# A two-block cross-attention and expert kernel: one integer move placed first, five weight loads spread, and repeated products on TensorE near the last turn of rows

**Profile.** One profiled execution on the slowest core, in us unless ns is written; L12 is line 12 of the kernel. 1 busy time (PEld: TensorE's weight loads), 2 busy tenths in 40 slices (PEclk: granted clock), 3 DMA queues, 4 the chain that ended last, 5 costly groups with the idle time before them and its releaser, 6 DMA issues.

```text
span 680.7 us, 16790 instructions; the slowest of 8 cores (670.0 to 680.7 us)
## 1 busy us (share of the span) xinstructions
PE 636.0 (93%) x6742; PEld 477.7 (70%) x6742; DVE 447.3 (66%) x853; ACT 466.0 (68%) x621; POOL 516.4 (76%) x345
## 2 busy tenths in 40 slices
PE   5889999999999999999999969999999988789988
PEld 4447677777777677778766647787777677757877
DVE  5776766666656575655788726656667865799944
ACT  3497877777777765775877647757767877556642
POOL 6559889998898876996898768969888735568820
PEclk9989999999999999999999979999999999869998
DMA  8569999999999998999999999999999992342000
GB/s 246 154 145 194 225 232 215 229 239 227 218 244 222 205 191 202 222 248 192 220 225 207 233 207 221 249 206 234 197 230 216 219 209 84 72 131 106 2 1 4
DMA packets 370477, 128.04 MB, mean 188 GB/s; under 512 B 354432, under 2 KB 360928, under 8 KB 370016
## 3 DMA queue, kind: packets, MB, share of 16 engines
q1 hardware_dynamic: 358304, 105.20, 82.5%
q10 hardware_dynamic: 12096, 21.77, 11.7%
HBM read 36.43 MB, written 0.11 MB: 54 GB/s over the span
## 4 chain that ended last, share of the span: by engine, by line
PE 69%; DVE 10%; issue 7%; POOL 5%; DMA 5%; ACT 2%; SPq 1%; DVEq 0%; POOLq 0%; ACTq 0%
PE ps L775 25%; PE ps L636 10%; PE ps L638 10%; PE ps L637 9%; PE ps L976 3%; DVE tile_score_maxima L1442 3%; PE ps L1021 2%; PE ps L954 2%; DMA W<-third_probabilities 1%; PE ps L787 1%; DMA W<-work 1%; PE ps L658 1%; POOL W L584 1%; PE ps L1060 1%; DVE work L1561 1%
## 5 line engine op out<-in xcount | busy, mean ns | idle before, releaser
L1442 DVE TENSOR_REDUCE tile_score_maxima<-ps 128x1 f32<-128x1500 f32 x112 | 192.5, 1718 | 145.7 <-PE ps L638 145.7
L775 PE MATMUL ps<-context_rows,W 128*128 128x128 bf16 (+1 forms) x2688 | 251.0, 220 | 9.7 <-DMA W<-work 6.0
L775 PEld LDWEIGHTS ps<-context_rows,W 128*128 128x128 bf16 (+1 forms) x2688 | 211.2, 96 | 17.1 <-issue 8.6
L775 PE MATMUL ps<-context_rows_low,W 128*128 128x128 bf16 x1344 | 165.4, 218 | 0.0
L1127 ACT ACTIVATE work<-ps,minus_maxima 128x1500 f32<-128x1500 f32 x75 | 113.3, 1511 | 65.6 <-DVE minus_maxima L1449 65.6
L584 POOL TENSOR_TENSOR work<-work 128x1500 bf16<-128x1500 f32 x38 | 116.1, 3055 | 38.8 <-ACT work L1137 28.9
L584 POOL TENSOR_TENSOR third_probabilities<-third_probabilities 128x1500 bf16<-128x1500 f32 x37 | 112.4, 3039 | 32.5 <-ACT third_probabilities L1137 30.5
L775 PEld LDWEIGHTS ps<-context_rows_low,W 128*128 128x128 bf16 x1344 | 130.2, 97 | 6.1 <-issue 1.4
L636 PE MATMUL ps<-context_T,queries_outputs 128*128 128x500 bf16 x336 | 129.4, 385 | 1.8 <-DVE rcol L1507 1.6
L638 PE MATMUL ps<-context_T,queries_outputs 128*128 128x500 bf16 x336 | 129.4, 385 | 0.0
L584 POOL TENSOR_TENSOR W<-work,x_rows 128x1500 bf16<-128x1500 f32 x37 | 112.7, 3046 | 19.9 <-ACT x_rows L1137 15.9
(11 more groups left out here) (277 smaller groups left out, 930.6 us busy)
## 6 DMA issues: line engine op xcount, KB each, us to landing
context_rows<-in_ctx_rows ACTq DMA_DIRECT2D x42, 256.0 KB, 4.2
context_T<-in_ctx_T ACTq DMA_DIRECT2D x42, 250.0 KB, 4.2
W<-in_W SPq DMA_DIRECT2D x3, 768.0 KB, 6.9
M_N_split<-in_V SPq DMA_DIRECT2D x1, 2048.0 KB, 8.2
context_rows<-in_ctx_rows SPq DMA_DIRECT2D x6, 256.0 KB, 8.3
context_T<-in_ctx_T SPq DMA_DIRECT2D x6, 250.0 KB, 7.2
queries_outputs<-M_N_split SPq DMA_DIRECT2D x32, 46.9 KB, 2.1
W<-in_W SPq DMA_DIRECT2D x5, 256.0 KB, 4.8
```

The costliest lines, as they stand in the source:

```text
L775: last = pe.matmul(outputs_of(tau), v[0:n, a, c, :], cx_part(b % 2, low, slice(C * c, C * (c + 1)))[0:n], start=a + c + low == 0, stop=a = ...
L1442: dve.tensor_reduce(m_raw[:, tau % 4:tau % 4 + 1], scores_of(tau), mybir.AxisListType.XY, ALU.max, negate=True).then_inc(sem("m_raw"), 1)
```

**Timings so far.**

| | before |
|---|---|
| time, median of 2 runs | 681.05 us (678.66 to 683.43) |
| the profiled execution's own time | 682.49 us |
| its span on the slowest core (core 4) | 680.7 us |
| spans of cores 0 to 7 | 672.0, 672.4, 673.0, 672.4, 680.7, 678.0, 673.1, 670.0 us |
| mean granted TensorE clock of cores 0 to 7 | 0.990, 0.982, 0.984, 0.987, 0.977, 0.982, 0.987, 0.984 |
| busy share of the span, core 4 | PE 93%, POOL 76%, ACT 68%, DVE 66% |
| PE in the chain that ended last | 69% |
| DMA queue of the transposes and SyncE's transfers | 82.5% of 16 engines' span |

**Reference program.**

```python
x = x + tanh(g_xattn[0]) * L0_xattn(layernorm(x), ctx)          # 16 heads of 64, 1500 keys per batch row
x = x + tanh(g_ffn[0])   * L0_ffn(layernorm(x))                 # 8 experts, each takes its top-k tokens
x = x + tanh(g_xattn[1]) * L1_xattn(layernorm(x), ctx, mask)    # 16 heads of 8
x = x + tanh(g_ffn[1])   * L1_ffn(layernorm(x))                 # 8 experts, each token takes its top 2

def L0_ffn(x, Wg, W1, b1, W2, b2):        # x: 16 x 56 tokens of 128
    S = sigmoid(xt @ Wg).T                # 8 x 896 scores
    G, I = top_k(S, k)                    # k = 224 tokens of each expert
    hid = gelu(einsum('ekh,ehf->ekf', xt[I], W1) + b1)
    out = (einsum('ekf,efh->ekh', hid, W2) + b2) * G[..., None]
    return zeros_like(xt).at[I].add(out)

def L1_ffn(x, Wr, W1, W2):
    weights, ids = top_k(flat @ Wr.T, 2); weights = softmax(weights)
    val, gate = split(einsum('nc,efc->nef', flat, W1))
    return einsum('nec,ne->nc', einsum('nef,ecf->nec', val * silu(gate), W2), router_weights)
```

**Change tried.** The move of the own scores is put ahead of the first item of key and value work instead of ahead of the fourth. The five loads of expert weights are issued after the transposes of tiles 52, 59, 66, 73 and 80, one in each seven tiles, instead of in five consecutive tiles from 70. TensorE gets products of a bf16 identity with 500 columns of context, written to a bank of PSUM that nothing reads: two ahead of its wait for the merged outputs, eight between the projection and the last turn of rows, and two behind the turn.

```diff
-W_AT, W1_EARLY = 70, (0, 1, 2, 3, 7)
+W1_EARLY = {52: 0, 59: 1, 66: 2, 73: 3, 80: 7}
...
-OWN_MOVE = 3
+OWN_MOVE = 0
...
-                if tau == W_AT:
+                if tau in W1_EARLY:
                     sp.wait_ge(sem("fold_lo"), 8)
                     sp.wait_ge(sem("ob_mm"), 1)
-                if 0 <= tau - W_AT < len(W1_EARLY):
-                    e = W1_EARLY[tau - W_AT]
+                    e = W1_EARLY[tau]
                     sp.dma_start(W1[:, e], W1_d[:, e]).then_inc(sem("ld_W1"), 16)
...
             for kind in (1, 0):
                 merge_outputs(OWN_B - 1, kind, range(3, 4))
+            def keep_busy(times):
+
+                for _ in range(times):
+                    pe.matmul(bank(1, BANKK), identb[:, :], cT_low[:, 0, 0:BANKK], start=True, stop=True)
+
+            keep_busy(2)
             pe.wait_ge(sem("om_done"), OWN_B)
             pe.matmul(bank(4, C, OWN), aT, woT, start=True, stop=True).then_inc(sem("proj1"), 1)
+            keep_busy(8)
             turn_rows(2)
+            keep_busy(2)
 
             pe.wait_ge(sem("n_xn"), 1)
             pe.matmul(bank(0)[0:OWN, 0:E], xn_own, small[:, WR:WR + E], start=True, stop=True).then_inc(sem("lg"), 1)
```

**Predicted.** The slowest core was taken to set the time; three separate edits sum as 681 - 4.4 (move) - 5 (spread loads) - 1.3 (repeats) = 670.3 us. Predicted 670.5 us, range 664 to 676.

**After the run.** Faster: a run takes 0.93% less time than it did.

The changed kernel takes 0.9907 of the time before (95% interval 0.9884 to 0.9929). Against the 681.05 us of before that is 674.7 us, 6.3 us less. The median of its 32 runs is 678.04 us, that of 31 runs of the kernel before, taken beside them, is 683.22 us. Both medians are of all runs; runs with a die at a lower clock, or over 1.5% above the fastest of their kernel, are left out of the ratios and of all means of core spans (with those of them whose clock was undisturbed counted in, the slowest core after would stand at 675.3 us in the mean instead of 674.1).

What follows compares the result with a forecast made beforehand.

Steps and rivals of the forecast that it cites:

- 4.4 us for the move: Own scores: counting can start 6.3 us earlier with the move first; the last expert's rows then end the weighted sum, 4.4 us gained.
- 5 us for the spread: Weight loads: spreading is worth up to 8 us on core 4; core 5, at 678.0 us, then sets the end; about 5 us or less.
- 1.3 us for the repeats: Last stage: repeats filling TensorE's waits keep the clock at 1.00; passes after the first down product gain 1.3 us.
- the forecast's mechanism: Own scores: once the count starts early, the last expert's rows end the weighted sum, so 4.4 of 6.3 us are gained.
- filled waits keep the clock at 1.00: Last stage, TensorE: if repeats filling the waits keep the clock at 1.00, passes after the first down product gain 1.3 us.
- The key pieces lost nothing: Key pieces behind the own move: they wait for ScalarE anyway and lose nothing.
- Eight repeats did fit their wait: Last stage, TensorE: eight repeats at 0.21 us are 1.7 us and fit the wait of 1.9.
- The wait from 659.7 to 662.9 us that the forecast named: TensorE in the last stage, before the sixteen product passes: it waited between 659.7 and 662.9 us, which repeats could fill.

**Why the prediction was wrong in size: each term was too large, the spread of the loads most.**

The forecast was 670.5 us, a range of 664 to 676 us, and a sum of three gains: 4.4 us for the move, 5 us for the spread of the loads, 1.3 us for the repeats, 10.7 us in all. The change made the kernel faster, as forecast, but by 6.3 us (ratio 0.9907, 0.9884 to 0.9929). The median of all its runs, 678.04 us, lies above the range; 674.7 us, the ratio times the time of before, lies inside it.

**Main cause of what was gained.** Half of the gain is the move of the own scores. It takes away VectorE's wait of 6.27 us ahead of its count of the scores. With the move put back alone, the stretch from the own rows (the end of the long stage of tiles) to the end grew from 115.5 to 118.9 us: 3.3 us. The repeats give 1.0 us (116.5 instead of 115.5 us without them). The spread of the loads, alone in the kernel before, gave 1.7 us (ratio 0.9975, 0.9938 to 1.0012). These add up to 6.0 of the 6.3 us. The ratios alone do not fix the shares: taken back out of the changed kernel one at a time, the spread, the move and the repeats cost 4.5, 3.7 and 2.0 us by them, each uncertain by some 2.5 us.

**The step that failed: 5 us for the spread.** It was read from one execution: the slowest core, 4, which had waited 5.1 us for a transpose behind the five loads, was to gain up to 8 us, and core 5 was then to end last, some 5 us earlier. Of the eight cores, core 4 had the longest wait; the mean core had lost about 3 us to such waits there. Measured, the spread gave 1.7 us alone, 2.4 us in the mean of all cores; put back into five consecutive tiles in the changed kernel, the loads cost the mean core 2.8 us (671.5 instead of 668.7 us) and the time 4.5 us by the ratios (0.9973, 0.9945 to 1.0002). Only the last of these leaves room for 5 us; what the other two edits leave of the 6.3 us is 2.0 us.

The forecast took the loads for harmless once they were seven tiles apart. Four of them are: between 265 and 430 us the eight cores' waits for transposes sum to 32.6 us in the mean of two kernels with clustered loads (25.2 and 39.9), 17.9 us in the mean of five with the spread (5.9 to 26.1), 3.5 us with the first four loads alone, and 6.2 us with no load among the tiles. The fifth load, behind tile 80, is not: in five kernels with it, 16 of the 40 profiled cores waited 1.2 to 5.6 us in one piece for a transpose between 405 and 432 us, behind its issue at 402 to 414 us. In the two kernels without it no core of 16 waited longer than 1.3 us there. (It does not strike every time: in the profiled execution of the changed kernel itself the longest such wait was 1.2 us.) With the fifth load alone taken behind the last transposes, the ratio was 0.9854 (0.9808 to 0.9900) and the mean core took 665.8 us, against 668.7 us for the changed kernel and 665.5 us with all five loads there (ratio 0.9835, 0.9790 to 0.9880). So the loads among the tiles cost the mean core some 6 us in all (671.5 us clustered, 665.5 us behind the tiles, the rest as in the changed kernel): more was to be had than the forecast said, and the change left half of it, nearly all behind one load.

The time is that of the slowest of eight cores, which stands 4 to 7 us above the mean core in every kernel here, so a core that now and then waits 5 us can cost the whole kernel more than the mean core loses. The loads are not the only such cause: on the core that ended last in the changed kernel's profiled execution, 7.1 of the 7.4 us of waits for transposes lay outside the stretch of the loads. What causes those is not shown.

Why the fifth load and not the others is not shown either. Read from the trace only: it comes behind the stretch in which TensorE waits for VectorE (2.7 to 3.1 us around 370 us, in all kernels) and GpSimd has an additional 0.94 us move of scores, and GpSimd is busy for the whole of 400 to 410 us on core 6 of the changed kernel, so a late transpose may find no lead to eat. A rival is open: the fifth load fetches the weights of the same expert in both orders, and in the kernels with clustered loads too the 6.13 us transpose behind which core 4 waited stood behind the fifth. No run gave it another place among the tiles, or another load its place.

**4.4 us for the move: 3.2 us were measured.** The forecast took the last expert's product as the end of the wait once the count is early. It overlooked VectorE's six mask copies ahead of the sum over experts. They now run beside GpSimd's splitting of keys and take 6.73 us instead of 2.84 us. They end at 578.68 us on core 6, though TensorE was through with the product for the gates of the rows, for which the sum waits, by 577.6 us. With the copies put behind the normalisation, that came 0.8 us earlier, and GpSimd's splits went back from up to 0.92 and 1.33 us to 0.60 and 1.14 us: the two engines slow each other. VectorE then waited 5.57 us for TensorE, which has the experts' products ahead of that for the gates, so the forecast's mechanism does hold once the copies are away, with 4.0 us (3.2 and 0.8) of the 4.4. The Trainium skill, "SBUF — State Buffer", section "SBUF: two separate sides", says that GpSimd and VectorE, the latter in a two-port mode or with two SBUF inputs, take turns on one pair of ports, which the first to come holds for its whole instruction. The trace agrees as far as it shows: a copy lasts 1.12 us (6.73 over six) beside GpSimd and 0.47 us without, and GpSimd's operations are stretched too. In which mode the copy runs, no trace here shows.

**1.3 us for the repeats: 0.9 to 1.0 us were measured.** The step was right that filled waits keep the clock at 1.00: the first sixteen passes of the last experts' first product took 3.59 us in the chain of core 4 before (3.73 us in its timeline) and take 2.02 us with the repeats. On core 6 they are over at 659.7 us, ahead of ScalarE's first activation at 660.30 us. But two of eight cores of the kernel before had already reached the end 16.4 us behind the turned rows (VectorE's copy of the rows turned last), as all do now: on them the clock was back within 4 us of the turned rows, against 5.5 us and more on the others, before it could hold up anything. The mean was 17.1 us, the gain thus 0.8 us plus 0.1 us in the turn. The Trainium skill, "TensorE: Matmul & The Clock Gate", section "What's actually happening", says that the low clock is the default and activity releases it; the rows agree, with 1.00 throughout the last stage on core 6 after and 0.50 from 660 to 664 us on a core with the repeats left out.

**What held.** The six copies apart, the rest behind the move passed its gain on: 3.2 us at the normalisation and 3.3 us at the end. The key pieces lost nothing by coming behind the move: GpSimd had waited for the own scores and for ScalarE anyway. Eight repeats did fit their wait: on core 6 they ran from 654.71 to 656.56 us, and the turn began at 656.77 us, when VectorE had the rows ready. (The wait from 659.7 to 662.9 us that the forecast named is two waits on core 4, with the projection between them from 660.56 us; and its sum comes to 670.3 us, not 670.5.)

**What to carry to other kernels.**

A wait read on the slowest core of one execution is the largest of eight draws: here 5.1 us on one core, and about 3 us in the mean. Take the mean of all cores for what a load costs, and ask what the slowest of them will be afterwards. Before a transfer is spread over a busy stretch, look for a place behind its last urgent transfer: here 4.4 us of the slowest core lay there, with nothing held up by the late landing. And when work of VectorE is brought forward, look at what GpSimd does at its new time.

**What was not expected of the hardware.**

A 256 KB load between transposes of one queue costs little itself (0.5 to 1.5 us of SyncE). But in the five kernels with the spread, the second transpose issued behind the fifth load held SyncE for 4.5 to 7.3 us on seven of 40 cores, all of them with long waits of TensorE, where it took 2.2 to 4.3 us on the other 33. The same was seen before the change (6.13 us, two issues behind the fifth load, ahead of the 5.1 us wait on core 4). It happened behind some loads only, and in the kernel with no load among the tiles a transpose held SyncE for 5.1 us on two of eight cores as well.

VectorE's copy of 107 x 1500 bf16 elements took 0.47 us alone and 1.12 us beside GpSimd's casts and subtractions, which themselves grew by 0.2 to 0.3 us each.
